# Three gaps in SBUF before the residual rows, inside the layer-norm statistics and before the weights of a two-block transformer kernel

## The edit

An unused tile of 384 bytes is allocated before `X`; the statistics tile `mv` has four numbers instead of three for each of its 8 entries (32 bytes more; the fourth is neither written nor read); an unused tile of 192 bytes is allocated behind `nmT`. By the sizes, `X`, `xn`, `xT_hi`, `xT_lo` and what follows up to `hid` begin at multiples of 512 bytes, as do `w13_0`, `w2_0`, `w13_1`, `w2_1`, `q1`, `probT1` and `k1`. `q0` and `k0` of the first attention begin 256 bytes past such a multiple. No instruction, wait or order is changed.

```diff
+        sb("X_gap", [P, 96])
         X = sb("X", [P, B * T, P])
         xn = sb("xn", [P, B, T, P])
         xT_hi = sb("xT_hi", [P, B, TOK], F32R)
...
         stats = sb("stats", [P, B, T, 6])
-        mv = sb("mv", [P, B, T, 3])
+        mv = sb("mv", [P, B, T, 4])
         vareps = sb("vareps", [P, B, T])
...
         nmT = sb("nmT", [PAD, 2, P], F32R)
+        sb("nmT_gap", [P, 48])
```

## What the kernel has to compute

```python
x = x + _L0_xattn_ref(_layernorm(x, axis=-1), ctx_768, Wq, Wk, Wv, Wo, bo)                  # 8 heads of 64, context 154 x 96
x = x + _L0_ffn_ref(_layernorm(x, axis=-1), w_gate, w1_e, w3_e, w2_e, w1_s, w3_s, w2_s)     # 16 experts of 64, 4 taken
x = x + _L1_xattn_ref(_layernorm(x, axis=-1), ctx_768, Wq, Wk, Wv, Wo)                      # 16 heads of 8
x = x + _L1_ffn_ref(_layernorm(x, axis=-1), router_w, experts_bias, w1, w3, w2, sw1, sw3, sw2)  # 8 experts of 256, 2 taken
# a feed-forward, for every token t and expert e:
#   sum_e combine[t, e] * (silu(x @ w1[e]) * (x @ w3[e])) @ w2[e]  +  the shared expert
```

## Baseline

| | |
|---|---|
| median of three runs | 231.01 us (230.37 to 232.49) |
| the profiled execution: own time / span | 230.61 us / 228.8 us |
| TensorE busy | 223.0 us, 97% of the span, granted clock 0.999 |
| TensorE weight loads (overlap with the matmuls) | 165.9 us, 73% |
| VectorE / ScalarE / GpSimd busy | 162.6 / 150.5 / 126.1 us |
| DMA | 17.04 MB in 10172 packets |
| matmuls of 512 columns in `product3` with the weights `w_hi`, `w_lo` (L1189, L1190, L1192) | 108 each |
| matmuls of 512 columns of the down projection (L1365, L1366, L1367) | 35 each |

### Its profile

How to read it: one execution, slowest core, us unless ns; L and a number is a source line. 1 busy time by engine, 2 the same in 40 slices (tenths; PEclk the granted TensorE clock), 3 DMA queues, 4 the chain that set the end, 5 groups by cost and what they waited for, 6 DMA issues and landing times.

```text
span 228.8 us, 4242 instructions
## 1 busy us (share of the span) xinstructions
PE 223.0 (97%) x1389; PEld 165.9 (73%) x1389; DVE 162.6 (71%) x483; ACT 150.5 (66%) x376; POOL 126.1 (55%) x127
## 2 busy tenths in 40 slices
PE   7999999999999999999999999999999999999994
PEld 3686766884978898888535553588888778888883
DVE  3599993888847954498958991626876966668684
ACT  2579999996377268443776698895647546363551
POOL 2736849692087908998420006319999400995521
PEclk9999999999999999999999999999999999999999
DMA  6990000000039917500600000035000004600002
GB/s 190 229 295 7 0 3 0 3 0 1 6 115 253 388 52 222 130 3 4 218 3 3 3 3 4 0 148 226 0 0 0 3 0 138 233 1 4 23 0 69
DMA packets 10172, 17.04 MB, mean 74 GB/s; under 512 B 3715, under 2 KB 5540, under 8 KB 9766
## 3 DMA queue, kind: packets, MB, share of 16 engines
q1 hardware_dynamic: 9926, 16.45, 23.1%
q10 hardware_dynamic: 224, 0.32, 0.4%
HBM read 16.08 MB, written 0.62 MB: 73 GB/s over the span
## 4 chain that ended last, share of the span: by engine, by line
PE 75%; ACT 7%; POOL 6%; DMA 5%; issue 2%; DVE 1%; SPq 1%; POOLq 0%
PE psum L1189 11%; PE psum L1192 10%; PE psum L1190 10%; PE psum L1279 4%; PE psum L1365 4%; PE psum L1367 4%; PE psum L1366 4%; PE psum L1478 3%; PE psum L1421 3%; PE psum L1267 3%; ACT prob L758 3%; POOL w_lo L655 3%; PE psum L1357 2%; PE psum L1443 2%; POOL act_s L712 2%
## 5 line engine op out<-in xcount | busy, mean ns | idle before, releaser
L712 POOL TENSOR_TENSOR act_s<-act_s,spread 128x512 f32<-128x512 f32 x35 | 44.5, 1293 | 14.9 <-DMA spread<-cw 7.8
L1189 PE MATMUL psum<-xT_hi,w_hi 128*128 128x512 f32 x108 | 44.3, 411 | 0.0
L1192 PE MATMUL psum<-xT_lo,w_hi 128*128 128x512 f32 x108 | 42.8, 396 | 0.0
L1190 PE MATMUL psum<-xT_hi,w_lo 128*128 128x512 f32 x108 | 42.6, 395 | 0.0
L807 ACT CAST q<-psum 128x512 fp32r<-128x512 f32 x35 | 20.6, 588 | 22.9 <-PE psum L1367 18.7
L1019 DVE TENSOR_TENSOR q<-psum,q 128x512 fp32r<-128x512 f32 x35 | 24.0, 688 | 15.8 <-ACT q L807 15.4
L661 POOL TENSOR_TENSOR rstd<-vareps,minus_half 128x4 f32<-128x4 f32 x8 | 8.1, 1014 | 47.8 <-DVE vareps L921 47.7
L797 ACT ACTIVATE act_s<-psum 128x512 f32<-128x512 f32 x39 | 22.7, 600 | 12.8 <-PE psum L1192 8.8
L1162 DVE TENSOR_REDUCE neg_max<-psum 128x2 f32<-128x308 f32 x64 | 25.9, 470 | 5.4 <-PE psum L1421 5.1
L712 POOL TENSOR_TENSOR hid<-hid,spread 128x512 f32<-128x512 f32 x13 | 16.5, 1296 | 16.8 <-DMA spread<-cw 14.2
L758 ACT ACTIVATE prob<-psum,neg_max 128x154 f32<-128x154 f32 x64 | 24.2, 430 | 0.8 <-DVE neg_max L963 0.6
(11 more groups left out here) (174 smaller groups left out, 464.2 us busy)
## 6 DMA issues: line engine op xcount, KB each, us to landing
spread<-cw SPq DMA_DIRECT2D x16, 256.0 KB, 4.7
spread<-cw SPq DMA_DIRECT2D x6, 512.0 KB, 5.5
w_src<-in_w SPq DMA_DIRECT2D x2, 1152.0 KB, 5.2
w_src<-in_w SPq DMA_DIRECT2D x1, 2304.0 KB, 11.3
spread<-cw SPq DMA_DIRECT2D x8, 128.0 KB, 3.1
w<-in_w SPq DMA_DIRECT2D x1, 576.0 KB, 6.7
out<-X SPq DMA_DIRECT2D x4, 128.0 KB, 1.8
wv<-in_wv SPq DMA_DIRECT2D x2, 192.0 KB, 4.8
```

The source lines that it names most:

```text
L712: pool.tensor_tensor(g, g, spread[:, slot, :], ALU.mult).then_inc(weighed, 1)
L1189: pe.matmul(dst, w_hi, xT_hi[:, b, :], start=True, stop=False)
L1190: pe.matmul(dst, w_lo, xT_hi[:, b, :], start=False, stop=False)
L1192: return pe.matmul(dst, w_hi, xT_lo[:, b, :], start=False, stop=True)
```

## Measured

Run time stayed within half a per cent, down by 0.48%.

The kernel after takes 229.34 us (median of 12 runs, 228.63 to 229.64); the kernel before took 230.53 us in the 12 runs beside it. The ratio is 0.9952, 95% interval 0.9939 to 0.9964: half a per cent faster, 1.1 us; the two medians are 1.2 us apart. The profiled span went from 228.8 to 227.7 us, at a granted clock of 0.999 and 1.0 (2.4 GHz in both).

What follows compares the result with a forecast made beforehand. The prediction took the kernel to be bound by TensorE (75% of the chain matmuls) and summed 231.0 - 0 (TensorE) - 0 (VectorE) - 0.5 (DMA) = 230.5 us, with 8 chances in 10 for 228.0 to 232.5 us.

Steps and rivals of the forecast that it cites:

- It can act through the time of an access and nothing else: Whole kernel: no instruction or wait changes, tiles only move, so only access time at another start address can differ.
- The term of TensorE is 0: Three-part products: down and hidden projections, streaming from differently placed tiles, both take 0.23 us start to start, so gain 0.
- DMA gives back 0.5 us: DMA, 5% of the chain, about 11 us: packets to aligned rows land some 5% sooner, saving 0.5 us.
- The way to a faster kernel: Three-part products: 0.01 us less per start-to-start at multiples of 512, 4 us, to 227 us; faster by over 1%: 0.20.
- The way to a slower kernel: Same-residue tiles make TensorE's reads meet other engines' writes: 0.01 us more per product matmul, 235 us; slower by over 1%: 0.08.

## Looking back

### Why the prediction was right in its number and wrong in its steps

**Main cause.** The change made the kernel 1.1 us faster (ratio 0.9952, 0.9939 to 0.9964) because the tile that TensorE streams in a three-part product and the tile of its weights now start at the same offset from a multiple of 512 bytes. (In a three-part product, rows and weights are each split into a rounded part and a remainder, and three matmuls of 512 columns add up.) With equal offsets a row of 15 such matmuls in the last feed-forward starts one every 226.7 ns; with offsets that differ, one every 233.3 ns. Equal offsets of 0, or of 128 with no gap before `X`, gave ratios of 0.9952 and 0.9958 to the kernel before. Streamed rows at 128 with weights at 0, rows at 0 with weights at 416, and rows at 0 with weights at 64 gave 0.9989, 1.0008 and 0.9997. The multiple of 512 is not needed, the equality is. It shows most cleanly in the last 91 us, from the first `wo` product of the second attention to the first `w_last` product: 89.96 to 90.06 us in the four kernels with equal offsets, 90.79 to 91.18 us in the four with unequal ones.

**"It can act through the time of an access and nothing else": nothing in the traces speaks against it.** On the engines other than TensorE no row of eight or more instructions changed by more than about 4 ns (ScalarE's copy of the attention sums 610 and 614 ns is the largest difference among those of 512 columns).

**"The term of TensorE is 0": wrong, and this is the step that failed.** It was argued from one place of the trace: a down product, whose rows stream from a tile 416 bytes past a multiple of 512, and a hidden product, whose rows stream from one 128 bytes past, both took 0.23 us to the next start. Three things were wrong with that. First, it compared one operand's address, and the pace hangs on two addresses together: moving the weights alone gained 0.1%, moving the streamed rows alone nothing, both 0.5%. Second, two decimals hide a difference of 2.9%: 226.7 and 233.3 ns both print as 0.23. Third, the trace of before already held a contrast: its down products, whose weights and streamed rows both start at 416, averaged 229.6 ns, its hidden products, with 128 and 416, 232.7 and 232.8 ns in the two feed-forwards. The mean durations said it too, 391 against 395 ns. What was measured in the term's place is 1.13 us less between the starts of the products, pauses included (0.25 in the first feed-forward; 0.68 in the hidden and 0.20 in the down products of the second).

**"DMA gives back 0.5 us": not shown.** No run shows packets that land sooner at aligned rows. The first load of `X` took 3.33 instead of 3.60 us in the profiled pair, but across eight profiles VectorE's wait for it ran from 3.0 to 4.6 us (3.0 to 4.6 with `X` at a multiple of 512, 3.5 to 4.0 with `X` at 128), and the kernel with `X` back at its old offset kept the whole gain in time. An effect of up to 0.2 us at the start is neither shown nor excluded.

**The number held by its width.** The forecast of 230.5 us is 1.2 us above the measured 229.34 us, as much as the whole effect; its range of 228.0 to 232.5 us was four times as wide as the effect and would have held the time of every kernel tried here. That is luck and not a sign that the mechanism was right.

**The way to a faster kernel was named, with too large a size and a wrong condition.** It said 0.01 us less per product and 4 us, at multiples of 512. The measured step is 6.6 ns in the row of 15 and 2 to 4 ns on average; most other rows lie between the two paces. The 429 products save 1.13 us.

**The way to a slower kernel (tiles that share an offset collide with other engines): wrong, the reverse is so for TensorE.** Sharing an offset is what makes its stream fast, and putting the tiles of the other engines at 128 left it fast (ratio 0.9955).

**Why half a per cent and not 2.9%.** Only the three-part products changed. They are 43% of the span in the chain, and on average the hidden ones became 1.2 and 1.8% faster in the two feed-forwards and the down ones 0.8%, not 2.9%. What they save in the first feed-forward need not reach the end: in the profiled pair TensorE waited 0.52 us instead of 0.23 us for hidden rows near 108 us, which GpSimd had still to weigh, and 0.25 us were lost there. From 134 us on, the kernel after gained 0.83 us.

The Trainium skill, page "SBUF — State Buffer", section "Who interferes with whom", lists two SBUF read ports for TensorE, one for the streamed operand and one for the weights, and calls them independent. By that alone the two tiles' addresses would not matter to each other, and the time would be that of before. The runs here show a link between them, 226.7 against 233.3 ns by the offset of one relative to the other, and the measurement decides. The same section says that DMA does not contend with an engine; the runs do not test that.

**What stays open.** Why equal offsets are faster is not shown, only that they are; whether the weight load and the stream meet in one part of SBUF was not tried by itself. Why most rows stay between the two paces is not shown either. Differences of 64, 128, 288 and 416 bytes are slow and 0 is fast, so a smaller period, such as 256, is not excluded. In the four kernels whose hidden products have unequal offsets, the down products had equal offsets themselves, and yet they averaged 229.6 to 232.0 ns against 227.7 to 227.9 in the four others. That fits a pace which carries over from the hidden products between them, but was not isolated. The products of the first attention are too few to tell (18 distances under 245 ns in most kernels, 230.8 to 233.6 ns on average); they were fastest, 230.8 ns, where only the weights of the feed-forwards had moved, which put the weights of that attention 256 bytes from the streamed rows. The second attention's projection has equal offsets in every kernel; its six distances average 229.3 to 233.7 ns, with no order between the two groups of kernels, again too few.

### What to carry to other kernels

Where a kernel is bound by back-to-back fp32r matmuls of 512 columns, try the streamed tile and the weight tile at the same offset from a multiple of 512 bytes; here that was worth up to 6.6 ns per matmul and 0.5% of the kernel, for a few hundred bytes of padding. Measure the pace over a long row (last start minus first, divided by the count), not by durations or by two neighbouring starts. When two halves of a layout change are each worth nothing, test them together before dropping them, and test "equal" apart from "aligned".

### What the runs showed of the hardware that was not expected

- The same row of 15 fp32r matmuls of 512 columns took 3.40 us in four kernels and 3.50 us in four others, 226.7 and 233.3 ns from start to start, at a granted clock of 2.4 GHz throughout. At 226.7 ns the single distances repeat 226, 227, 227 ns; at 233.3 ns they run from 224 to 238 ns.
- The pace depends on the offset of the weights relative to the streamed rows, not on that of either: 128/128 is as fast as 0/0, and 64 bytes of difference are as slow as 416.
- The other engines took the same time at either start. The rows: VectorE's 512-column subtraction 688 and 690 ns before (416 and 128 bytes past a multiple of 512), 688 and 691 ns after (at multiples of 512); ScalarE's cast into `q` 588 and 588 ns; GpSimd's weighing of `act_s` 1293 and 1292 ns.
